# A four-layer transformer kernel: four score slots, paired value sums, reordered loads and an earlier first group of block 2

## What was changed

- The biases of block 1 come as single rows on ScalarE's DMA queue and are spread over the partitions by TensorE with a row of ones; before, three broadcasting loads on SyncE's queue did it. The query weights now lie in a product buffer.
- The statistics, the addition and the normalised, turned input of block 2's group 0 are made inside the last steps of block 1, the addition on GpSimd; half of the latent product goes before the last score sum.
- The last columns of quad 1 are stored and loaded ahead of those of quads 2 to 7, and its values apart from its keys. The peak rows of quad 0 go by ScalarE's queue; those of quad 1 ahead of the weights of block 4.
- Block 3 has four slots for units, three banks for pieces and turns, and one bank for the sums of both halves. The batches come in another order; the value sums come two batches at a time, from a ring of 16 exponential buffers instead of 8. ScalarE copies the turned sums to SBUF, VectorE only takes the reciprocal, GpSimd multiplies.

The core of the diff:

```diff
-        SLOTS = 3
+        SLOTS = 4
...
             prod = sb("a_prod", [P, 2, D0 * D0 * G0], stack=sa)
+            wq0 = prod[:, 0, :].rearrange("p (k n) -> p k n", k=KC)
             prov = sb("a_prov", [P, 2, D0 * D0 * G0], stack=sa)
+            b_row = prov[0:1, 0, 0:I0 * (R0 + 2)]
+            one_row = prov[0:1, 1, 0:P]
...
                                      ins[w].rearrange("(k p) n -> p k n", p=P)).then_inc(w_a, 16)
-                    sp.dma_start(bq0[:, :], ins["bq0"].partition_broadcast(P)).then_inc(w_b, 16)
-                    for j, b in enumerate(("bk0", "bv0")):
-                        sp.dma_start(b0[:, (j + 1) * I0:(j + 2) * I0],
-                                     ins[b].partition_broadcast(P)).then_inc(w_b, 16)
...
-                    dve.wait_ge(w_b, 16 * 3)
-                    ch.link(nc.vector.tensor_reduce(b0[:, 0:I0], bq0[:, :].rearrange("p (i r) -> p i r", r=R0),
-                                                    X_AXIS, ALU.add))
+                    dve.wait_ge(a_bb, 2)
+                    nc.vector.tensor_reduce(b0[:, 0:I0], psum[:, AV_BANK, :].rearrange("p (i r) -> p i r", r=R0),
+                                            X_AXIS, ALU.add)
+                    ch.link(nc.vector.tensor_copy(b0[:, I0:3 * I0], psum[:, SUM_BANK + 1, 0:2 * I0]))
...
                             step(it * 2 + u, u)
-                    for n in range(TILES - 4, TILES):
+                    chain2 = Chain(dve, a_v2)
+
+                    def mixed0():
+                        for t in GROUP0:
+                            last = nc.vector.bn_aggr(mtmp[:, 0:5:4, t], mixed_st[:, t, :])
+                        last.then_inc(a_mixed, 1)
...
+                    def norm0():
+                        dve.wait_ge(a_mixed_sd, 1)
+                        chain2.link(nc.vector.reciprocal(mtmp[:, 5, 0:GT], mtmp[:, 4, 0:GT]))
+                        for t in GROUP0:
+                            nc.vector.tensor_scalar(ln0[:, t, :], mixed[:, t, :], mtmp[:, 0, t:t + 1],
+                                                    mtmp[:, 5, t:t + 1], ALU.subtract, ALU.mult).then_inc(a_ln, 1)
...
+
+                    for n in range(TILES - 4, TILES - 2):
                         step(n, n % 2)
+                        mixed0() if n == TILES - 4 else norm0()
+                    n, u = TILES - 2, 0
+                    stats0()
+                    ch.begin(head + n * LINKS)
+                    weigh(n + 1, 1 - u)
+                    collect(n, u)
+                    offset0()
+                    share(n + 1, 1 - u)
...
                             low_weights(pool, nc.gpsimd, n - 1)
+                    for t in GROUP0:
+                        pool.wait_ge(a_ln, t + 1)
+                        x3 = xs[:, t, :].rearrange("p (i r) -> p i r", r=R0)
+                        nc.gpsimd.tensor_tensor(
+                            x3, x3, ln0[:, t, :].rearrange("p (i o) -> p i o", o=1).broadcast_to([P, I0, R0]),
+                            ALU.add).then_inc(a_added, 1)
 
                 @block.scalar
...
+                    for b, at_, n in (("bq0", 0, I0 * R0), ("bk0", I0 * R0, I0), ("bv0", I0 * (R0 + 1), I0)):
+                        act.dma_start(b_row[:, at_:at_ + n], ins[b].partition_broadcast(1)).then_inc(w_b, 16)
...
-
                 @block.tensor
                 def _(pe):
+                    pe.wait_ge(w_b, 16 * 3)
+                    pe.wait_ge(a_one, 1)
+                    nc.tensor.matmul(psum[:, AV_BANK, :], one_row[:, :], b_row[:, 0:I0 * R0],
+                                     start=True, stop=True).then_inc(a_bb, 1)
...
+
+                        pe.wait_ge(w_e, 16 * 2)
+                        for mc in range(LAT // P):
+                            last = nc.tensor.matmul(psum[:, 4 + lc, :], expert_t[:, mc, lc * P:(lc + 1) * P],
+                                                    fc2[:, mc, :], start=(mc == 0), stop=(mc == LAT // P - 1))
+                        return last
+
                     for n in range(TILES):
...
+            def store_quad(eng, j, n, done):
+
+                eng.dma_start((q_scr, k_scr)[j][:, n * P:(n + 1) * P, LAST_COLS].rearrange("a p n -> p a n"),
+                              LAST_PARTS[:, :, j * KC + n, :]).then_inc(done, 16)
...
                 for part in range(N_PARTS):
-                    eng.dma_start((q_scr, k_scr)[j][part, P:E, LAST_COLS].rearrange("(c p) n -> p c n", p=P),
-                                  LAST_PARTS[:, part, j * KC + 1:(j + 1) * KC, :]).then_inc(b_ql, 16)
+                    eng.dma_start((q_scr, k_scr)[j][part, 2 * P:E, LAST_COLS].rearrange("(c p) n -> p c n", p=P),
+                                  LAST_PARTS[:, part, j * KC + 2:(j + 1) * KC, :]).then_inc(b_ql, 16)
 
...
-                    after_block1(range(0, GT))
-                    input2(0)
                     dve.wait_ge(b_gh, 1)
                     nc.vector.tensor_tensor(gate_l[:, :, :], gate[:, :, :], gate_h[:, :, :].bitcast(F32),
                                             ALU.subtract).then_inc(b_gl, 1)
-                    low_input2(0)
-
+                    finish(mixed_st[:, GT:, :], mtmp[:, :, GT:], TILES - GT, I0)
...
                     dve.wait_ge(a_lh, 1)
                     nc.vector.tensor_tensor(lat_l[:, :, :], psum[:, S_BANK:S_BANK + 2, :], lat_h[:, :, :].bitcast(F32),
...
-                    for j, scr in enumerate((q_scr, k_scr)):
-                        act.dma_start(scr[:, 0:P, LAST_COLS].rearrange("a p n -> p a n"),
-                                      LAST_PARTS[:, :, j * KC, :]).then_inc(b_q0, 16)
+                    for j in range(2):
+                        store_quad(act, j, 0, b_q0)
...
-        batches = [(0, 0), (1, 0), (0, 1), (1, 1), (0, 2), (0, 3), (1, 2), (1, 4), (1, 5), (1, 6), (1, 7), (1, 3)]
+        batches = [(0, 0), (0, 1), (0, 2), (0, 3), (1, 4), (1, 5), (1, 6), (1, 7), (1, 0), (1, 1), (1, 2), (1, 3)]
...
                 for h in range(QH):
-                    if h == 4:
-                        if m == 0 and behind:
-                            yield "last pv", NBATCH - 1
-                        if m:
-                            yield "pv", m - 1
                     yield "piece", m * QH + h
                     done += on_scalar(m)
                     while feed and fed * pieces <= done * total * pace:
                         fed += on_vector(feed[0])
                         yield feed.pop(0)
...
-                    yield "pv", m - 1
                 if m == HALF0 + 3:
                     yield "turn", 0
+                if m and not ahead:
+                    yield "pv", m - 1
+                elif m and m % 2 == 0:
+                    yield "pv", m - 2
+                    yield "pv", m - 1
             yield from feed
 
 
-        PIECE_BANKS = (3, 4, 5)
-        LAST_BANKS = PIECE_BANKS + tuple(u for u in range(SLOTS) if u != (FIRST - 1) % SLOTS)
...
+        PIECE_BANKS = (4, 5, 6)
+        PV_BANK = 7
+        PT_RING = 4 * QH
...
                                          mp[:, j, :]).then_inc(c_mrow, 16)
 
-                    load(1, 1)
+                    sp.wait_ge(b_q1, 2 * 16)
+                    load_stacks(sp, 1, qs[1], ks[1], slice(0, S), c_ld[1])
+                    sp.wait_ge(b_vo, TILES * 16)
                     load_values(0, 0)
-                    peaks(0, 0)
+                    sp.wait_ge(b_ql, STORES * 16)
+                    sp.wait_ge(c_mrow, 48)
+                    load_values(1, 1)
                     for u in range(2, 4):
                         load(u, u)
+                    peaks(1, 1)
                     for dst, name in ((wo, "wo"), (w4, "w4"), (lora_a, "lora_a")):
                         sp.dma_start(dst[:, :, :], ins[name].rearrange("(k p) n -> p k n", p=P)).then_inc(w_d, 16)
...
+
+                    def scale(n, half):
+
+                        pool.wait_ge(c_rec, n * 2 + half + 1)
+                        from_ = raw[:, half, :, :, :]
+                        to = ctx[:, n // 2, half * 4:half * 4 + 4, n % 2 * QH * HD:(n % 2 + 1) * QH * HD]\
+                            .rearrange("p t (h d) -> p t h d", d=HD)
+                        nc.gpsimd.tensor_tensor(to, from_[:, :, :, 0:HD],
+                                                rec[:, half, :].rearrange("p (t h o) -> p t h o", h=QH, o=1)
+                                                .broadcast_to([P, TILES // 2, QH, HD]), ALU.mult).then_inc(c_ctx, 1)
 
...
-                                contexts(last, 1)
-                            if m == HALF0 + 2:
+                    def context(n, half):
+
+                        k = line["turn", n, half]
+                        act.wait_ge(c_sb, k + 1)
+                        if n:
+                            act.wait_ge(c_ctx, n * 2 + half - 1)
+                        c4 = psum[:, line_bank[k], :].rearrange("p (t h w) -> p t h w", h=QH, w=VW)
+                        nc.scalar.activation(raw[:, half, :, :, :], c4[:, :, :, 0:HD + 1],
```

(117 more changed lines are left out.)

248 lines of the change are left out of this document (138 added, 110 removed).

## The program it belongs to

```python
# block 1: attention across the 16 features of one head, per row
q = x @ Wq + bq;  k = x @ Wk + bk;  v = x @ Wv + bv      # 32 query heads, 8 key heads
out = einsum(softmax(einsum('bsdh,bseh->bsde', q, k) / 4), v)
# block 2: a shared MLP and a routed low-rank path, with its own gamma and beta
h = relu(x @ up_w) ** 2 @ down_w
routed = ((x @ fc1_w) @ expert_w * sum(top2(x @ gate_w))) @ fc2_w
# block 3: causal attention, 32 heads of 16, rope, softmax over 1024 keys
scores = q @ k.T / 4 + (1 - tril) * -66504.0;  ctx = softmax(scores) @ v;  ctx @ out_w + out_b
# block 4: a linear layer and 8 LoRA experts weighted by a router on the mean row
```

## The kernel as it stood

| | |
|---|---|
| time, median of 3 runs | 689.32 us (686.77 to 690.13) |
| profiled execution, its time | 685.28 us |
| profiled execution, span of the slowest core | 683.6 us (all cores 674.6 to 683.6) |
| TensorE busy | 587.2 us, 86% |
| VectorE busy | 488.3 us, 71% |
| ScalarE busy | 277.4 us, 41% |
| GpSimd busy | 239.6 us, 35% |
| granted TensorE clock, mean of the cores | 0.921 to 0.930 |

### Profiler output for the unedited kernel

One profiled execution on the slowest core, in us unless ns is written; L12 is line 12 of the kernel. 1 busy time (PEld: TensorE's weight loads), 2 busy tenths in 40 slices (PEclk: granted clock), 3 DMA queues, 4 the chain that ended last, 5 costly groups with the idle time before them and its releaser, 6 DMA issues. The chain is left out here.

```text
span 683.6 us, 10023 instructions; the slowest of 8 cores (674.6 to 683.6 us)
## 1 busy us (share of the span) xinstructions
PE 587.2 (86%) x3288; PEld 345.5 (51%) x3288; DVE 488.3 (71%) x1210; ACT 277.4 (41%) x611; POOL 239.6 (35%) x362
## 2 busy tenths in 40 slices
PE   2689737999999899889675999999999999888986
PEld 1366527888888878778411333333333333223433
DVE  2669987555454587987797887888888887504884
ACT  1144131313131521223210566767766666783221
POOL 0569805115050506555516132323232232343000
PEclk9899965999999999999855799999999999998998
DMA  6712016000000011236459997071734000000000
GB/s 152 260 42 82 32 30 177 2 1 1 1 1 0 22 42 61 70 115 185 163 130 174 171 260 115 12 124 22 106 52 75 4 1 1 3 1 1 0 1 31
DMA packets 46419, 46.55 MB, mean 68 GB/s; under 512 B 7712, under 2 KB 33184, under 8 KB 46368
## 3 DMA queue, kind: packets, MB, share of 16 engines
q1 hardware_dynamic: 43888, 44.74, 28.1%
q10 hardware_dynamic: 2480, 1.18, 0.6%
HBM read 34.70 MB, written 11.01 MB: 67 GB/s over the span
## 5 line engine op out<-in xcount | busy, mean ns | idle before, releaser
L1456 ACT ACTIVATE c_pt<-psum 128x512 f32<-128x512 f32 (+3 forms) x384 | 162.9, 494 | 90.8 <-PE psum L1576 89.2
L1433 POOL TENSOR_SCALAR_AFFINE_SELECT c_pt<-c_pt 128x128 f32<-128x128 f32 x256 | 71.9, 292 | 174.1 <-ACT c_pt L1456 169.3
L176 DVE CUSTOM_DVE_ANT_0 c_junk<-psum,mixed 128x512 bf16<-128x512 f32 (+2 forms) x232 | 108.3, 489 | 28.0 <-PE psum L167 27.6
L167 PE MATMUL psum<-ks,qs 96*128 96x512 bf16 (+3 forms) x288 | 92.0, 342 | 13.0 <-DMA vs<-v_scr 6.3
L179 DVE TENSOR_REDUCE row_mx<-psum 128x1 f32<-128x512 f32 x128 | 87.8, 686 | 8.2 <-PE psum L167 7.6
L1591 PE MATMUL psum<-c_pt,vs 128*32 128x512 f32 (+3 forms) x768 | 81.8, 498 | 2.9 <-ACT c_pt L1456 2.0
L1576 PE MATMUL psum<-qs,ks 99*128 99x512 bf16 (+3 forms) x288 | 81.4, 329 | 1.8 <-DMA qs<-c_mp 1.1
L1576 PEld LDWEIGHTS psum<-qs,ks 99*128 99x128 bf16 x288 | 26.3, 97 | 58.6 <-ACT c_pt L1456 41.6
L167 PEld LDWEIGHTS psum<-ks,qs 96*128 96x128 bf16 x288 | 28.4, 99 | 52.2 <-DVE row_mx L176 19.0
L959 POOL TENSOR_TENSOR b_room<-b_room 128x256 f32<-128x256 f32 x32 | 21.3, 669 | 86.6 <-ACT b_room L1026 86.6
L455 POOL TENSOR_TENSOR a_prod<-a_qkv 128x2048 f32<-128x2048 f32 x8 | 39.1, 4886 | 24.1 <-DVE a_qkv L356 24.1
(11 more groups left out here) (245 smaller groups left out, 1181.0 us busy)
## 6 DMA issues: line engine op xcount, KB each, us to landing
ks<-k_scr SPq DMA_DIRECT2D x36, 128.0 KB, 4.7
qs<-q_scr SPq DMA_DIRECT2D x36, 128.0 KB, 7.1
v_scr<-b_v SPq DMA_DIRECT2D x8, 512.0 KB, 2.7
vs<-v_scr SPq DMA_DIRECT2D x8, 512.0 KB, 9.5
stage<-in_w SPq DMA_DIRECT2D x6, 512.0 KB, 4.0
stage<-in_up SPq DMA_DIRECT2D x4, 512.0 KB, 9.0
stage<-in_down SPq DMA_DIRECT2D x4, 512.0 KB, 3.8
q_scr<-b_room SPq DMA_DIRECT2D x6, 256.0 KB, 2.9
```

The costliest lines, as they stand in the source:

```text
L167: return nc.tensor.matmul(psum_part[:, 0:hi - lo], q[0:KR, h, i * P:(i + 1) * P], k[0:KR, h, lo:hi], start=True, stop=True)
L176: return nc.vector.tensor_tensor_reduce(out=junk[:, 0:w], in0=psum_part[:, 0:w], in1=causal[:, 512 - w:512], scale=1.0, scalar=-3.4e38, op ...
L1433: nc.gpsimd.affine_select(out=blk, in_=blk, compare_op=ALU.is_ge, fill=0.0, base=0, pattern=[[1, P]], channel_multiplier=-1).then_inc(c_af, 1)
L1456: nc.scalar.activation(pt[:, p % (2 * QH), 0:w], psum[:, bank, 0:w], ACT.Exp, scale=SCALE3).then_inc(c_ex, 1)
```

## Forecast, written ahead of the run

TensorE's in-order stream, busy 94.7 of 100 us, was taken to bound block 3. The terms 4.5 + 5 + 6 + 10 = 25.5 us took 689 to about 664 us, range 646 to 681.

## On the chip

The kernel now needs 2.6% less time.

The changed kernel took 671.7 us, the median of four runs (668.0 to 676.4); the kernel before, timed beside it on the same chip, took 686.8 to 690.1 us. The ratio is 0.9738, 95% interval 0.9697 to 0.9779: 2.6% faster, 18 us. The forecast was 664 us, 646 to 681.

The account below looks back on a forecast made before the run.

Parts of the forecast that it names:

- longer rings: Block 3: with paired sums and fewer turns, should remove part of TensorE's 5% idle and some drain; 1.3 us a quad together.
- Start, 4.5 us by biases spread by TensorE: Start of block 1: VectorE should begin near 18.5 us instead of 22.95, about 4.5 us less.
- all on the path: Start of block 1: the whole 4.5 us was counted as saved, since block 1 waits for the first tile.
- an even share: Start: first project matmuls end near 22.3 us, so the first of two tiles was put near 18.4.
- Blocks 1 to 2, 5 us by making group 0 in block 1: Joint of 9.4 us: group 0's work moves into block 1; 3 us come back, 1.5 stay, 5 us less.
- Before block 3, 6 us by loading quad 1's keys first: Before block 3: TensorE stood 6.30 us for quad 1, values arriving last; keys alone, stored and loaded first, save 6 us.
- should be there: Before block 3: quad 1's keys, stored and loaded first, were expected to have arrived when TensorE needs them; 6 us less.
- Block 3, 10 us, 1.3 us a quad: Block 3: longer rings, paired sums and half as many turns save 1.3 us a quad, 10 us over eight.
- paired sums and half as many turns: Block 3: with longer rings, should cut part of TensorE's idle and some drain at each turn; 1.3 us a quad together.
- The context work off VectorE is off the path: Block 3: moving the context products, 12 of 424 ns in 180 us, off VectorE was given no gain.
- The way to slower, a wait of 2.5 us in each half for the one bank of sums: Block 3: TensorE waits for ScalarE's copy, 2.5 us in each of 16 halves, 40 us, giving 704; slower had chance 0.08.

## Afterwards

### Why the prediction was right or wrong

The total held: 664 us was forecast, with a range of 646 to 681, and 671.7 us was measured. The sum behind it did not. Of its four terms three, 15.5 us together, brought nothing at the median core of the profiled execution, and the fourth, 10 us, came to 15.2. Of the three reasons given for it one held, the longer rings, and there the fourth slot; the peak rows, loaded sooner, had no term. That the total came within 8 us is luck: errors of both signs met.

**The main cause** of the 18 us is the fourth slot in the ring of score units in block 3. The changed kernel with three slots, everything else kept, took 689.4 us, ratio 0.9993 (0.9969 to 1.0016) to the kernel before: the whole gain is gone. One quad then takes 32.1 us instead of 29.1; with the sums taken singly it is 31.9 against 29.0, so the slot is worth 3 us a quad either way. The wait it shortens is the one of TensorE's unit weight loads for VectorE's row maxima: on core 1 22.8 us in 90 with three slots, 8.3 with four, 15.7 in the kernel before. It is not the clock: with single sums the granted clock was 1.00 in this stretch at either number of slots. Each slot is a bank of PSUM. The Trainium skill, "Perfetto Trace Analysis", section "Matmuls", says that independent matmul groups should rotate through different PSUM banks so that the engines emptying one overlap the next group's matmuls; the traces agree, with 29.1 us a quad at four banks and 32.1 at three.

**The second cause** is the row that loads quad 1's peaks ahead of the late weights. Putting it back behind them alone cost 5 us in time (676.8 us) and 9.9 us in block 3, where TensorE stood 3.7 to 11.7 us for it on the eight cores. In the kernel before the same wait was 0.8 to 5.8 us, and quads 0 and 1 together took 6.0 us more than two later quads. The forecast gave it no term.

Point by point:

- *Start, 4.5 us by biases spread by TensorE.* The step that failed is "all on the path", read from one core. The reduction of the biases began at 15.0 to 23.0 us on different cores before, and the row that the term was read from is of a late one, where the wait was 10.46 us; on the eight cores it was 3.0 to 11.4 us. The first tile was put at 18.4 us by an even share; on core 0 its eight matmuls end at 19.71. And the addition now waits for the projections, which became later: on core 1 they begin at 14.07 us instead of 11.33, behind the load of the values' weights, and take 7.99 us instead of 6.07, so the first addition comes at 19.59 instead of 15.99. What made this load later is open. Block 1 of the median core ends at 101.4 us instead of 101.5, in the other kernels that have the change and leave its block 1 as it is at 100.3 to 101.1. On the late cores of before it did matter: on core 0, the slowest in the profiled execution, block 2 starts 6.1 us sooner (108.2 to 102.1), by this term and the next together.
- *Blocks 1 to 2, 5 us by making group 0 in block 1.* The work did move, but the root of its variance was put ahead of a chunk of late weights in ScalarE's order, and its wait of 4.77 us went on through GpSimd to the end of block 1. With the root moved behind that chunk block 2 starts 4.6 us sooner (96.8 us) and the ratio to the kernel before is 0.9601. The forecast looked at how full VectorE is and not at what stands behind the new work in the other queues.
- *Before block 3, 6 us by loading quad 1's keys first.* The step that failed is "should be there". The 6.30 us were read from core 0; on the eight cores TensorE stood 2.3 to 6.8 us there before and 2.3 to 5.7 after, on core 1 4.55 us for the values and then 5.17 for the queries. There the loads of quad 1's keys and queries were issued from 350.6 us instead of 346.5: they wait for the stores of the last columns, which took 5.5 to 7.8 us to land (medians of core 1) where they had taken 2.8 to 3.2. Inside quad 0's units TensorE stood another 1.9 to 6.6 us for quad 0's own queries, where in the kernel before no core stood for a load. From quad 0's first unit to the first exponential the median core takes 45.3 us instead of 44.3; in the other five kernels with the new order it took 42.8 to 43.8, in the other one with the old order 46.8. So the order is worth about 2 us on the average of these executions, and not 6. No run changed it alone, and why the stores land later is open.
- *Block 3, 10 us, 1.3 us a quad.* Mis-sized, and two of its three reasons fell. (A quad of before takes 30.7 to 30.9 us by the starts of its first exponentials, not 30.) Block 3 became 15.2 us shorter (246.9 to 231.7): 1.0 to 1.7 us in each of quads 2 to 6, near what was forecast, and 7.8 us in quads 0 and 1, with the peak rows. The "longer rings" hold, as far as they are the ring of units (the ring of exponentials was not changed alone); "paired sums and half as many turns" gave none of it: with single sums the kernel took 665.9 us, at 29.0 us a quad. On the kernel before, pairs with a longer ring of exponentials made it 1.1% slower (698.7 us, 32.2 us a quad).
- *The context work off VectorE is off the path.* Nothing contradicts it: with three slots and pairs a quad takes 32.1 us with the contexts on GpSimd and 32.2 in the old arrangement with them on VectorE, though other things differ between these two.
- *The way to slower, a wait of 2.5 us in each half for the one bank of sums.* It did not come: before all 768 matmuls of the sums TensorE was idle for 2.0 us, all of it for exponentials and none for ScalarE's copy, as this line of the changed kernel's profile shows (count, busy us, mean ns, idle before):

```profile
L1780 PE MATMUL psum<-c_pt,vs 128*32 128x512 f32 (+3 forms) x768 | 73.1, 492 | 2.0 <-ACT c_pt L1613 2.0
```

The parts of block 3 nearly add up in median durations: the slot 20.4 us less (252.1 to 231.7), the peak rows about 6 less by the two long quads of before, and the remaining rearrangement about 10.4 us more (32.1 against 30.8 us a quad at three slots, over eight quads), in sum 16 less against a measured 15.2. What of that remainder costs 1 us a quad even with single sums is open. So is a fourth slot alone on the kernel before, which was not tried; its two banks of sums stand where the slot would go.

### What to carry to other kernels

Where one in-order engine fills a ring that another empties, and does something else in between, count the ring's slots against the longest of these interruptions: here a slot more turned 32.1 us a quad into 29.1, and lengthening the interruption from 1.00 to 1.86 us at the longest, without a further slot, made the kernel before 1.1% slower. When work is moved into an earlier stage, look at what stands behind it in each engine's order: a wait of 4.77 us at one small root on ScalarE took back a term of 5 us. Read a joint on all cores before giving it a price, since the slowest core's wait can be twice that of another (10.46 and 4.14 us here), and a number read from one execution can be a few us off.

### What was not expected of the hardware

In the profiled run of the change the granted clock of cores 0 and 1 was 0.81 from about 607 to 648 us and again from about 655 to 668, between TensorE's two levels of 1.2 and 2.4 GHz, after dense matmuls and in the midst of them. Windows from 605 to 650 us (busy us of PE, PEld, DVE, ACT, POOL, clock, DMA share, GB/s), core 0:

```profile
605.00:650.00 45.00, 41.71 (x154) 17.96 (x153) 33.23 (x90) 8.68 (x24) 2.55 (x3) 0.81 0.00 1
```

and core 3 of the same die:

```profile
605.00:650.00 45.00, 41.62 (x173) 18.39 (x173) 36.36 (x97) 11.60 (x28) 4.65 (x5) 0.96 0.00 1
```

Equally busy, core 0 gets through 154 matmuls and core 3, at 0.96, through 173. Block 4 took 69.9 us on cores 0 and 1 and 58.5 to 61.5 us on the other six, so these two cores set the span of 671.3 us (the median core ended at 664.6). The Trainium skill, "TensorE: Matmul & The Clock Gate", section "Seeing it yourself", describes a peak-current limiter that takes the whole die to 13/16 of the clock. The value agrees (0.81); the reach does not, since two of the die's four cores had it here while all four were in block 4, and the measurement decides. In the profiled run with single sums the same level came in block 2, on all eight cores but in pairs: on cores 0 and 1 from 117 us for 5.6 us, on cores 4 and 5 from 119 us for 15.2 us.
